# Recurrence stage of a four-layer graph kernel: one decay half two states ahead, du later on GpSimd, PE's gathering ahead of its sum

## The diff under test

Three programs of the recurrence stage are reordered; the arithmetic is the same. GpSimd makes the sum of dt and its logarithm behind product 12 as before, but the product du = dt * u behind product 14. PE makes the sum into y, and the skip term, last in each unit and not right behind the spread. ScalarE makes the decay of half 0 two units ahead, behind the state copy, and the decay of half 1 one unit ahead, before it.

```diff
--- before.py
+++ after.py
@@ -1171,10 +1171,12 @@
                 pool.tensor_tensor(conv[k % 2][:, :, :], conv[k % 2][:, :, :], tap[k % 2][:, :, :], ALU.add)\
                     .then_inc(tap_added, 1)
 
-            def inputs(k):
+            def add_log(k):
                 pool.wait_ge(log_ready, k + 1)
                 pool.tensor_tensor(dt[k % 2][:, :, :], dt[k % 2][:, :, :], du[k % 2][:, :, :], ALU.add)\
                     .then_inc(dt_sum, 1)
+
+            def make_du(k):
                 pool.wait_ge(dt_sum, k + 1)
                 pool.tensor_tensor(du[k % 2][:, :, :], dt[k % 2][:, :, :], u, ALU.mult).then_inc(du_ready, 1)
 
@@ -1197,7 +1199,9 @@
                     if 5 <= n < 5 + TAPS - 1:
                         add_tap(k, n - 5)
                     if n == 12:
-                        inputs(k)
+                        add_log(k)
+                    if n == 14:
+                        make_du(k)
             x_power(STEPS - 1)
 
         @block.tensor
@@ -1358,10 +1362,6 @@
                 k = c + 1
                 if m + 1 < UNITS:
                     spread(m + 1)
-                if m >= LAG:
-                    add(m - LAG)
-                if n == 2:
-                    skip(c)
                 if c + 2 < STEPS:
                     gather(c + 2, n, False)
                 if k < STEPS:
@@ -1384,6 +1384,10 @@
                         split_low(k)
                 if n in (14, 15):
                     project_z(c, n - 14)
+                if m >= LAG:
+                    add(m - LAG)
+                if n == 2:
+                    skip(c)
             for m in range(UNITS - LAG, UNITS):
                 add(m)
             output(STEPS - 1, None)
@@ -1541,19 +1545,21 @@
             act.activation(du[0][:, :, :], du[0][:, :, :], ACT.Ln, bias=1.0).then_inc(log_ready, 1)
             next_part(0, 2)
             act.wait_ge(w_ready, 1)
-            for d in range(D):
-                decay(0, d)
+            decay(0, 0)
+            decay(0, 1)
+            decay(1, 0)
             for m in range(UNITS):
                 c, n = divmod(m, STATE)
                 k = c + 1
                 if n == 0 and k < STEPS:
                     keep_ax(k)
                 if m + 1 < UNITS:
-                    for d in range(D):
-                        decay(m + 1, d)
+                    decay(m + 1, 1)
 
                 act.wait_ge(scanned, D * (m + 1))
                 act.activation(state[:, n, :], X[m % XRING][:, :, CHUNK - 1], ACT.Copy).then_inc(h_ready, 1)
+                if m + 2 < UNITS:
+                    decay(m + 2, 0)
                 if k < STEPS:
                     if n == 0:
                         relu(k)
```

## The program it belongs to

```python
h = jax.nn.relu(adj @ x @ gcn_w + gcn_b)
mu = h.mean(-1, keepdims=True)
var = h.var(-1, keepdims=True)
h = (h - mu) * lax.rsqrt(var + EPS) * ln_g + ln_b
# _mamba(h, ...), L = 4096 nodes, D_INNER = 256, D_STATE = 16, DT_RANK = 8
xz = h @ w_in
xc, z = (xz[:, :D_INNER], xz[:, D_INNER:])
xpad = jnp.pad(xc, ((D_CONV - 1, 0), (0, 0)))
xconv = sum((xpad[k:k + L] * conv_w[:, k] for k in range(D_CONV))) + conv_b
u = jax.nn.silu(xconv)
dbc = u @ w_xp
dt = jax.nn.softplus(dbc[:, :DT_RANK] @ w_dt + b_dt)
B = dbc[:, DT_RANK:DT_RANK + D_STATE]
C = dbc[:, DT_RANK + D_STATE:]
A = -jnp.exp(A_log)
dA = jnp.exp(dt[:, :, None] * A[None])
dBu = dt[:, :, None] * B[:, None, :] * u[:, :, None]

def step(hst, inp):
    dAt, dBut, Ct = inp
    hst = dAt * hst + dBut
    return (hst, hst @ Ct)
_, ys = lax.scan(step, jnp.zeros((D_INNER, D_STATE), h.dtype), (dA, dBu, C))
y = ys + u * D_skip
y = y * jax.nn.silu(z)
return y @ w_out
```

## Where the time went without the edit

| what | us |
|---|---|
| three timed runs | 1587.01, 1594.5, 1594.99 |
| the profiled execution | 1591.16 (span 1589.6) |
| PE busy over the span | 1349.6 (85%) |
| VectorE (DVE) busy | 1125.3 (71%) |
| ScalarE (ACT) busy | 999.7 (63%) |
| GpSimd (POOL) busy | 480.8 (30%) |
| 400 to 880 us: DVE busy | 432.1 of 480 |

### One profiled run, no edit

The page is one execution under the profiler, slowest core; times in us unless marked ns, Lnnn a source line. Parts: engine busy times, 40 slices in busy tenths (PEclk is TensorE's granted clock), DMA queues, the critical chain, the costliest instruction groups (busy, mean ns, idle before and its releaser), DMA issues. The chain is left out here.

```text
span 1589.6 us, 25652 instructions
## 1 busy us (share of the span) xinstructions
PE 1349.6 (85%) x8532; PEld 910.2 (57%) x8532; DVE 1125.3 (71%) x2153; ACT 999.7 (63%) x1793; POOL 480.8 (30%) x309
## 2 busy tenths in 40 slices
PE   5899999589888898988776399947999993899996
PEld 4688888233334343443322155526788883788885
DVE  5765675368999898998999422238676665777876
ACT  5787886257676776767664200017787864888873
POOL 1011000227787777777876112110000000000000
PEclk8999999789999999999999699979999996999998
DMA  9999900212222212222232455521001001112121
GB/s 124 113 116 119 108 20 27 77 28 67 70 64 73 74 61 79 67 67 78 64 80 83 112 166 162 162 73 54 20 20 40 20 26 55 47 41 58 33 60 34
DMA packets 157313, 112.87 MB, mean 71 GB/s; under 512 B 8088, under 2 KB 136128, under 8 KB 157248
## 3 DMA queue, kind: packets, MB, share of 16 engines
q1 hardware_dynamic: 122336, 89.03, 20.0%
q0 software_dynamic: 34864, 23.07, 13.9%
q10 hardware_dynamic: 48, 0.02, 0.0%
HBM read 134.87 MB, written 10.78 MB: 92 GB/s over the span
## 5 line engine op out<-in xcount | busy, mean ns | idle before, releaser
L1187 POOL TENSOR_TENSOR mamba_X<-mamba_X,mamba_C 128x1024 f32<-128x1024 f32 x128 | 300.8, 2354 | 146.7 <-ACT mamba_state L1556 140.2
L1701 DVE TENSOR_TENSOR_SCAN mamba_X<-mamba_dA,mamba_state,mamba_X 128x512 f32<-128x512 f32 x256 | 314.3, 1269 | 38.2 <-ACT mamba_dA L1516 35.2
L1322 PE MATMUL mamba_y<-mamba_X,kept_ident 128*128 128x512 f32 x512 | 251.5, 614 | 30.1 <-POOL mamba_X L1187 20.0
L479 PE MATMUL gat_bank<-gat_G,gat_m 128*128 128x259 f16 x2048 | 234.5, 278 | 22.9 <-DVE gat_G L752 15.1
L479 PE MATMUL mix_bank<-mix_G,mix_m 128*128 128x256 f16 x2048 | 228.8, 276 | 28.6 <-DVE mix_G L752 25.4
L479 PE MATMUL spread_bank<-spread_G,spread_m 128*128 128x260 f16 x2048 | 232.7, 276 | 20.1 <-DVE spread_G L752 16.7
L479 PEld LDWEIGHTS mix_bank<-mix_G,mix_m 128*128 128x128 fp8e4 x2048 | 202.0, 99 | 55.4 <-issue 27.6
L479 PEld LDWEIGHTS gat_bank<-gat_G,gat_m 128*128 128x128 fp8e4 x2048 | 201.2, 99 | 56.1 <-issue 20.6
L479 PEld LDWEIGHTS spread_bank<-spread_G,spread_m 128*128 128x128 fp8e4 x2048 | 199.6, 98 | 53.0 <-issue 16.4
L1516 ACT ACTIVATE mamba_dA<-mamba_dt,mamba_A 128x512 f32<-128x512 f32 x256 | 167.7, 678 | 53.8 <-DVE mamba_X L1701 52.0
L513 ACT ACTIVATE mix_m<-mix_s_now,last_s 128x512 int8<-128x512 f32 x256 | 161.2, 711 | 30.7 <-PE mix_bank L479 15.8
(11 more groups left out here) (322 smaller groups left out, 1562.5 us busy)
## 6 DMA issues: line engine op xcount, KB each, us to landing
mamba_C<-scratch_dt SPq DMA_DIRECT2D x128, 256.0 KB, 3.2
gcn_stage<-kept_adj SPq DMA_DIRECT2D x64, 256.0 KB, 2.7
kept_adj<-in_adjT POOLq DMA_DIRECT2D x7, 2048.0 KB, 43.6
spread_xt<-scratch_x SPq DMA_DIRECT2D x12, 256.0 KB, 3.8
mix_xt<-scratch_feat SPq DMA_DIRECT2D x12, 256.0 KB, 4.7
kept_adj<-in_xT SPq DMA_DIRECT2D x4, 512.0 KB, 6.3
kept_adj<-in_adjT POOLq DMA_DIRECT2D x4, 512.0 KB, 14.4
gat_xt<-in_x SPq DMA_DIRECT2D x8, 256.0 KB, 9.7
```

The lines of the kernel that those rows point to most:

```text
L479: mm = pe.matmul(bank[2 * b + k][:, 0:part_width(k, wide)], mask, Gw[k][:, GROUP * g + t, :], start=(g == 0 and t == 0), stop=(g == GROUPS ...
L1187: pool.tensor_tensor(x, x, per_tile(C[m % CRING][:, :]), ALU.mult).then_inc(hC_ready, 1)
L1322: mm = pe.matmul(ps_y[:, d, :], ident[:, :], X[m % XRING][:, d, :], start=(n == 0), stop=(n == STATE - 1))
L1701: dve.tensor_tensor_scan(x[:, d, :], dA[:, i % ARING, :], x[:, d, :], state[:, n, d:d + 1], ALU.mult, ALU.add).then_inc(scanned, 1)
```

## Timing with the edit

New time over old: 1.0019, so close to no change.

The changed kernel took 1594.22 us (median of 12 runs) against 1591.45 us before (12 runs): a ratio of 1.0019, 95% interval 1.001 to 1.0028. A gain of about 15 us was forecast and none came; it is about 0.2% slower. The forecast was taken off 1594.5 us, the median of the first three runs; that of all twelve runs of the kernel before is 3 us lower. The profiled execution of the changed kernel has a span of 1592.0 us.

The account below looks back on a forecast made before the run. VectorE was taken to bound the recurrence stage. About 1.0 us at the turn plus 1.2 to 1.4 us from earlier waits, less 0.2 us, made 2.1 us a chunk, times seven 15 us off 1594.5: 1580 us, range 1568 to 1592.

Parts of the forecast that it names:

- The decay order nearly removes the waits of 0.69, 1.61 and 1.19 us a chunk: VectorE's waits ahead of the chunk turn, mostly for ScalarE's decays: nearly gone, gaining 1.2 to 1.4 us a chunk.
- du behind product 14 brings a new wait of about 3 us a chunk, and the turn still gains 1.0 us: Chunk turn: du ends near 747.8, VectorE asks near 744.8; this wait replaces two others, the turn gaining about 1.0 us.
- The waits of 0.97 and 1.71 us at the turn close: VectorE's waits before state 1 of the next chunk should close, as gathering and z ahead of PE's sum end the gate earlier.
- The sum of 2.1 us a chunk: Recurrence stage: about 1.0 us at the turn plus 1.2 to 1.4 us from earlier waits, less some 0.2 us.
- PE's sum at the end of a state costs some 0.2 us a chunk, at the readout: PE's last sum into y comes later before the readout, taking some 0.2 us a chunk off the gain.

## Review

### Why the prediction was wrong

**The main cause.** The new decay order freed about 34 us of VectorE's waits (35.2 to 1.4 us), and two new waits took all of it: 17.9 us for du, and 24.1 us for PE's spread row where it had been 9.0 us. More than half of the latter is PE's clock. The sum into y now stands behind the low-rank product, which waits for u; so PE idles 2.15 and 1.19 us with little work between, its granted clock falls from 1.00 to 0.50, and the low-rank product and the sum, 3.74 and 2.89 us in place of 1.97 and 1.88, run wholly or in part at half clock in front of the spread that VectorE needs. With throwaway products in PE's idle stretches, and nothing moved, both ran at full clock, the wait for the spread row fell from 24.1 to 11.4 us and the kernel from 1594.2 to 1582.8 us (ratio to before 0.9948, interval 0.9932 to 0.9965). Place and clock cost only together: with the sum back ahead of the low-rank product in that one state the clock fell all the same, and the kernel took 1580.9 us.

Point by point:

- *The decay order nearly removes the waits of 0.69, 1.61 and 1.19 us a chunk, worth 1.2 to 1.4 us a chunk net.* Right in mechanism. Alone, though, it moved the time by 0.1% (1589.5 us): PE now idled 3.00 us for GpSimd's product 13 and not 2.51, and the sum behind that took 3.54 us or more in six of seven turns, where it had taken 1.98 us in five of seven. With filler at that one place the decay order alone gave 1578.3 us, 13 us less than before, of which the filler would have given about 2 us without the decay order (an estimate).
- *du behind product 14 brings a new wait of about 3 us a chunk, and the turn still gains 1.0 us.* The wait is right: 2.60 us, 17.9 us in all. The gain is not shown. With du back behind product 12 the kernel took 1596.2 us, no less than the changed one. With filler on PE in states 8, 9 and 0 as well it took 1573.1 us, 9.7 us less than with du behind product 14 and filler in states 8 and 9. So, once the clock is held up, the later du looks like a loss; how much of the 9.7 us is the filler in state 0 was not isolated.
- *The waits of 0.97 and 1.71 us at the turn close.* Mostly right: after the change no decay wait is left there, and 1.2 us for the spread row in two chunks. Ahead of the first of them the clock was low (0.51 to 0.64 from 411 to 415 us).
- *The sum of 2.1 us a chunk.* It does not follow from its own terms: waits of 0.69, 1.61 and 1.19 us make 3.5 us and not 1.2 to 1.4, and 3 us in place of 0.97 and 1.71 us is no gain of 1.0 us. That 1.0 us comes out only if product 12, and all behind it, is already about 1.2 us earlier, and then those 1.2 us are counted again in the sum. By the waits alone it would be 3.0 us a chunk, 21 us. Measured, VectorE's waits for decays, du and the spread row fell from 44.2 to 43.4 us, 0.1 us a chunk.
- *PE's sum at the end of a state costs some 0.2 us a chunk, at the readout.* This is the step that failed. Only the readout was looked at, and not which of PE's side products waits for another engine while VectorE waits for the next spread. In one chunk of the changed kernel, VectorE's waits for the spread row in four states running were 3.15, 0.34, 0.34 and 0.16 us, 4.0 us in all, and before none. The waits for the spread row went from 9.0 to 24.1 us, 2.2 us a chunk where 0.2 had been put. With the sum put ahead of the low-rank product in this one state the kernel took 1580.9 us. That this is near the 1580 forecast for the whole change confirms nothing: it is 10.3 us less than before and not 15, and it is what is left of terms that were off both ways.
- *PE's clock has no term in the sum.* The second failure, and the larger one: 2.74 us of a wait of 3.15 us were the clock's. That is the part of the wait that filler took away. The chunks of the changed kernel agree without any experiment: where the low-rank product took 2.57 us (at 587 us in the trace) the wait for the spread was 1.04 us, where it took 3.74 us it was 3.15 us.

The Trainium skill, page "TensorE: Matmul & The Clock Gate", section on the HAM clock gate (Part 1), says "the default state is throttled, and activity releases the throttle". The traces agree: 1.00 while PE was busy, 0.50 from 450 us on behind the thin stretch, 1.00 again at 456 us after full work. The same page's section "HAM oscillation" advises, for a thin matmul kernel that waits for DMA, to restructure the loop so that PE stays warm, which is at the higher clock. Here no loop was restructured; filler kept PE warm, for 11 us on the changed kernel.

Left open: why the same idle stretch sometimes drops the clock and sometimes doesn't (below), and what the rest of the waits for the spread row is. Of the 11.4 us that stay with filler, 2.9 us stand at the spread behind the low-rank product and 5.0 us at the three spreads after it, with the clock at 1.00 in one chunk (448 to 454 us of that trace); 3.5 us stand at the passage from one chunk to the next, where the clock was 0.50 at 478 to 480 us. In the states with side work VectorE's products started 4.05 us apart (at 456.61 and 460.66 us) where 3.60 us is its own pace (446.17 to 449.77 us, ahead of the wait), which fits the waits of 0.34 us. That the order causes them was not isolated.

### What to carry to other kernels

Before a piece of work is moved behind another in an in-order queue, ask which pieces in front of it wait for someone else, and what the bottleneck engine needs next from this queue: a side product that waits must not have the moved piece between itself and that need. A piece that "only fills" a wait on PE may be holding the clock up; read the granted clock of the stretch with the idle time that the move will open, and price the work behind it at either level. Here the same sum took 1.88 us at 1.00 and 3.33 us where the clock was mostly 0.50. If a trace shows lower clock on the path, throwaway products in the idle stretch are a cheap test of it, since they move nothing else. Look at the clock in every chunk and not in one, since it falls in some of them only.

### What the runs showed of the hardware that was not expected

- Short idle times were enough for the clock to fall: 2.35 us in one piece, or 2.15 and 1.19 us with 1.25 us of work between.
- The same idle stretch can go either way. At seven turns of the kernel before PE idled 2.50 to 2.54 us, and the sum behind that was slow in two; with the decay order alone it idled 3.00 to 3.17 us, and the sum was slow in six. Two turns of the kernel before:

```profile
473.60 1.98 PE L1322 MATMUL mamba_y<-mamba_X,kept_ident 128*128 128x512 f32 x4 [2.51 <-POOL mamba_X L1187]
...
541.43 3.43 PE L1322 MATMUL mamba_y<-mamba_X,kept_ident 128*128 128x512 f32 x4 [2.50 <-POOL mamba_X L1187]
```

- More work made the kernel faster: 21 extra products of 0.86 us on PE, three in each of seven chunks, took 11.5 us off the changed kernel.
